# Packed 64-row query/key tiles with keys laid out by DMA, and TensorE's selector and output projection placed behind the attention sums

### What does this kernel compute?

```python
xw = window_partition(layernorm(x))          # 64 windows of 7 x 7 = 49 tokens per image
q, k, v = xw @ qkv_w.T + qkv_b               # C = 64, 8 heads of 8
attn = q @ k.T * HD ** -0.5 + rpb            # + mask in the shifted block
attn = softmax(attn)
o = (attn @ v) @ proj_w.T + proj_b
x = x + window_reverse(o)
```

### What does the change do?

Queries and keys of both images are made by two matmuls of 64 rows each into banks 0 and 1 (image 0's columns are query then key, image 1's key then query) and kept in one tile `qk`. The projection for strip s+2 is made in the last step of strip s. For every strip but the first, 16 small DMAs on the SP queue lay the keys into key blocks that were cleared once; for the first strip VectorE makes them with 8 products of 64 partitions. The values are projected by matmuls of 64 rows and 32 columns into banks 2 and 3, and the tile of the values has a section for each image. In TensorE's program the selector matmuls and the output projection stand behind the value sums of the same step.

```diff
-TW = {"q": 0, "k": 128, "v": 256, "w1": 384, "p": 384 + FF}
+TW = {"qk": 0, "v": P, "w1": 384, "p": 384 + FF}
@@ tiles
-            qsb = sbt("qsb", [P, 2, STRIP + 16])
-            ksb = sbt("ksb", [P, STRIP])
+            qk = sbt("qk", [P, 2, 2, STRIP + 16])
-            vb = sbt("vb", [P, 2, NW * VSTEP])
+            vb = sbt("vb", [P, 2, 2, NW * VSTEP])
@@ cleared at the start
-                    for m in (qsb[:, :, :], prob[:, :, :, :], vb[:, :, :]):
+                    for m in (kbd[:, :, :, :], qk[:, :, :, :], prob[:, :, :, :], vb[:, :, :, :]):
@@ when
                 def queries_in(i):
-                    return i // PAIR + 1 if i % PAIR == 1 and i // PAIR + 1 < NW else None
-
-                def keys_in(i):
-                    return i // PAIR + 1 if i % PAIR == 0 and i // PAIR + 1 < NW else None
+                    s = 1 if i == 0 else i // PAIR + 2 if i % PAIR == PAIR - 1 else NW
+                    return s if s < NW else None
+                def copied(s):
+                    n = NW // 2 if s % 2 else NW // 2 - 1
+                    return 16 * 2 * HEADS * (it * n + (s + 1) // 2)
@@ TensorE
                     def queries_of(s):
                         pe.wait_ge(s_xn, norms * CH + s + 1)
-                        pe.matmul(banks[0][:, 0:STRIP], tw[:, it, TW["q"]:TW["q"] + P],
-                                  XN[:, s * STRIP:(s + 1) * STRIP], start=True, stop=True).then_inc(sa["q"], 1)
-                    def keys_of(s):
...
+                        for m in range(2):
+                            rows = slice(m * C, (m + 1) * C)
+                            last = pe.matmul(banks[m][:, 0:STRIP], tw[rows, it, TW["qk"]:TW["qk"] + P],
+                                             XN[rows, s * STRIP:(s + 1) * STRIP], start=True, stop=True)
+                        last.then_inc(sa["qk"], 1)
                     def values_of(s):
...
-                            for e in range(2):
-                                last = pe.matmul(banks[2][e * C:(e + 1) * C, n * C:(n + 1) * C], XN[:, w:w + C],
-                                                 tw[:, it, TW["v"] + e * C:TW["v"] + (e + 1) * C],
-                                                 start=True, stop=True)
+                            for m in range(2):
+                                rows = slice(m * C, (m + 1) * C)
+                                for e in range(2):
+                                    a = TW["v"] + e * QUAD
+                                    last = pe.matmul(banks[2 + m][e * C:(e + 1) * C, n * QUAD:(n + 1) * QUAD],
+                                                     XN[rows, w:w + C], tw[rows, it, a:a + QUAD],
+                                                     start=True, stop=True)
@@ TensorE, scores of a strip's first step
-                                pe.wait_ge(sa["kbd"], at("kbd", HALF * NW, HALF * s + HALF - 1))
-                                pe.wait_ge(sa["qev"], at("qev", NW, s))
+                                if s:
+                                    pe.wait_ge(s_kd[s % 2], copied(s))
+                                else:
+                                    pe.wait_ge(sa["kbd"], HEADS * (it + 1))
+                                pe.wait_ge(sa["qkev"], at("qkev", 2 * NW, 2 * s + 1))
@@ TensorE: these two move from ahead of the value sums to behind them
                         s = behind(i, 2 * PAIR)
                         if s is not None:
                             pe.wait_ge(sa["rcp"], at("rcp", NW, s))
                             for p in range(PAIR):
                                 last = pe.matmul(pair_bank(s)[:, p * 2 * WIN:(p + 1) * 2 * WIN], pick[:, p, :], rcp[:, :],
                                                  start=True, stop=True)
                             last.then_inc(sa["bc"], 1)
                         s = behind(i, 2 * PAIR + 1)
                         if s is not None:
                             pe.wait_ge(sa["nrm"], at("nrm", NW, s))
                             pe.matmul(pair_bank(s)[:, 0:STRIP], tw[:, it, TW["p"]:TW["p"] + P], osb[:, :],
                                       start=True, stop=True).then_inc(sa["pj"], 1)
@@ ScalarE
+                        for m in range(2):
+                            act.activation(qk[:, s % 2, m, 0:STRIP], banks[m][:, 0:STRIP], ACT.Identity,
+                                           bias=tv[:, it, TV["qk"] + m:TV["qk"] + m + 1]).then_inc(sa["qkev"], 1)
@@ VectorE
-                    key_blocks(0, range(HALF))
+                    for m in range(2):
+                        dve.wait_ge(sa["qkev"], at("qkev", 2 * NW, m))
+                        to, rows = slice(m * C, (m + 1) * C), slice((1 - m) * C, (2 - m) * C)
+                        for h in range(HALF):
+                            dve.tensor_scalar(kbd[to, 0, h, :], qk[rows, 0, m, 0:STRIP], headmask[rows, h:h + 1], None,
+                                              ALU.mult).then_inc(sa["kbd"], 1)
...
-                        if queries_in(i) is not None:
-                            key_blocks(queries_in(i), range(0, HALF // 2))
-                        if values_in(i) is not None:
-                            key_blocks(values_in(i), range(HALF // 2, HALF))
@@ SyncE
+                @block.sync
+                def _(sp):
+                    if it == 0:
+                        sp.wait_ge(s_tc, 4)
+                    for s in range(1, NW):
+                        sp.wait_ge(sa["qkev"], at("qkev", 2 * NW, 2 * s + 1))
+                        if s >= 2:
+                            sp.wait_ge(sa["s"], at("s", NI, PAIR * (s - 1) - 1))
+                        for m in range(2):
+                            for b in range(HEADS):
+                                h, to, a = b % HALF, m * C + b * HD, (1 - m) * C + b * HD
+                                sp.dma_start(kbd[to:to + HD, s % 2, h, :], qk[a:a + HD, s % 2, m, 0:STRIP])\
+                                    .then_inc(s_kd[s % 2], 16)
```

More of the change, by code:

```diff
@@ L51 @@
 SLOT_N = SLOT_AT + QUAD
-VIMG = HALF * QUAD + QUAD // 2
-VSTEP = 2 * VIMG
+VSTEP = HALF * QUAD
 SEQ = TOK + 1
@@ L72 @@
 QSCALE = float(HD) ** -0.5
-TW = {"q": 0, "k": 128, "v": 256, "w1": 384, "p": 384 + FF}
+TW = {"qk": 0, "v": P, "w1": 384, "p": 384 + FF}
 TW["w2"] = TW["p"] + P
 TW_N = TW["w2"] + FF
-TV = {"g1": 0, "b1": 1, "g2": 3, "b2": 4, "p": 6, "f2": 7, "q": 8, "k": 9, "v": 10, "f1": 11}
+TV = {"g1": 0, "b1": 1, "g2": 3, "b2": 4, "p": 6, "f2": 7, "qk": 8, "v": 10, "f1": 11}
 TV_N = 13
@@ L460, in vit_tower @@
             sa = {n: sem("att_" + n) for n in (
-                "q", "k", "qev", "kev", "kbd", "v", "s", "add", "max", "sub", "exp", "t", "tev", "vev", "av",
+                "qk", "qkev", "kbd", "v", "s", "add", "max", "sub", "exp", "t", "tev", "vev", "av",
                 "rcp", "oev", "bc", "nrm", "pb", "pbev", "pj", "pev")}
+            s_kd = [sem(f"att_key_blocks_copied_{n}") for n in range(2)]
             s_res = {n: sem(f"att_residual_{n}") for n in (0, SHIFT)}
@@ L566, in _ @@
                 def _(pool):
-                    for m in (qsb[:, :, :], prob[:, :, :, :], vb[:, :, :]):
+                    for m in (kbd[:, :, :, :], qk[:, :, :, :], prob[:, :, :, :], vb[:, :, :, :]):
                         pool.memset(m, 0.0).then_inc(s_tc, 1)
-                    pool.wait_ge(s_tc, 3)
+                    pool.wait_ge(s_tc, 4)
                 def stored(e, k):
@@ L677, in queries_in, with values @@
                 def queries_in(i):
-                    return i // PAIR + 1 if i % PAIR == 1 and i // PAIR + 1 < NW else None
-                def keys_in(i):
-                    return i // PAIR + 1 if i % PAIR == 0 and i // PAIR + 1 < NW else None
+                    s = 1 if i == 0 else i // PAIR + 2 if i % PAIR == PAIR - 1 else NW
+                    return s if s < NW else None
+                def values(s):
+                    return vb[:, s % 2, :, :].rearrange("p m x -> p (m x)")
+                def copied(s):
+                    n = NW // 2 if s % 2 else NW // 2 - 1
+                    return 16 * 2 * HEADS * (it * n + (s + 1) // 2)
                 def values_in(i):
@@ L693, in queries_of @@
                         pe.wait_ge(s_xn, norms * CH + s + 1)
-                        pe.matmul(banks[0][:, 0:STRIP], tw[:, it, TW["q"]:TW["q"] + P],
-                                  XN[:, s * STRIP:(s + 1) * STRIP], start=True, stop=True).then_inc(sa["q"], 1)
-                    def keys_of(s):
-                        pe.wait_ge(s_xn, norms * CH + s + 1)
-                        pe.matmul(banks[1][:, 0:STRIP], tw[:, it, TW["k"]:TW["k"] + P],
-                                  XN[:, s * STRIP:(s + 1) * STRIP], start=True, stop=True).then_inc(sa["k"], 1)
+                        for m in range(2):
[3 more added lines that the diff above has]
+                        last.then_inc(sa["qk"], 1)
                     def values_of(s):
@@ L717, in _ @@
                     queries_of(0)
-                    keys_of(0)
```

(57 more changed lines are left out.)

### What does the profiler show before the change?

How to read it: one execution, slowest core, us unless ns; L and a number is a source line. 1 busy time by engine, 2 the same in 40 slices (tenths; PEclk the granted TensorE clock), 3 DMA queues, 4 the chain that set the end, 5 groups by cost and what they waited for, 6 DMA issues and landing times.

```text
span 880.6 us, 20890 instructions; the slowest of 8 cores (877.3 to 880.6 us)
## 1 busy us (share of the span) xinstructions
PE 784.6 (89%) x8447; PEld 460.6 (52%) x8447; DVE 528.1 (60%) x867; ACT 565.1 (64%) x1092; POOL 281.0 (32%) x272
## 2 busy tenths in 40 slices
PE   6978999889789999898999899989999897899994
PEld 3446666633466666344854574466348433534432
DVE  4567878734678786347582675558265746363332
ACT  1556666668466666665777677766767776366662
POOL 3144444401345444112420070024005200255663
PEclk9969999999699999999999999999999998799998
DMA  4050000000000000001000000000000000354883
GB/s 92 5 187 3 2 3 3 3 1 1 1 4 2 3 3 3 1 1 50 1 1 1 1 2 0 1 2 1 1 1 1 0 1 1 90 120 102 151 137 78
DMA packets 28325, 23.40 MB, mean 27 GB/s; under 512 B 18037, under 2 KB 26869, under 8 KB 28070
## 3 DMA queue, kind: packets, MB, share of 16 engines
q1 hardware_dynamic: 27838, 21.97, 11.7%
q10 hardware_dynamic: 392, 0.09, 0.0%
HBM read 20.08 MB, written 1.81 MB: 25 GB/s over the span
## 4 chain that ended last, share of the span: by engine, by line
PE 66%; DVE 16%; ACT 8%; issue 5%; POOL 1%; DMA 1%; POOLq 0%; DVEq 0%; SPq 0%; ACTq 0%
PE psum L235 8%; PE psum L396 8%; PE psum L387 7%; DVE ssb L913 5%; PE psum L1645 4%; PE psum L1654 4%; PE psum L1219 3%; DVE Y L892 3%; PE psum L756 3%; PE psum L1230 3%; PE psum L733 3%; PE psum L1133 2%; PE psum L1208 2%; PE psum L1350 2%; PE psum L764 2%
## 5 line engine op out<-in xcount | busy, mean ns | idle before, releaser
L946 POOL TENSOR_TENSOR ssb<-ssb,smax 128x784 f32<-128x784 f32 x64 | 99.2, 1549 | 131.5 <-DVE smax L917 131.5
L235 PE MATMUL psum<-KS,spread 128*128 128x396 f32 (+1 forms) x240 | 99.5, 539 | 8.0 <-ACT KS L248 2.7
L254 ACT ACTIVATE rs<-psum,rows 128x396 f32<-128x396 f32 (+1 forms) x128 | 74.3, 590 | 49.5 <-PE psum L235 45.5
L1712 ACT ACTIVATE hid<-psum,mv 128x396 f32<-128x396 f32 x128 | 65.2, 591 | 35.0 <-PE psum L1645 35.0
L1310 POOL TENSOR_TENSOR qs<-raw,qm 99x512 f32<-99x512 f32 x16 | 17.2, 1077 | 204.9 <-DVE qm L1280 204.9
L1733 DVE SCALAR_TENSOR_TENSOR pos<-psum,mv,KS 128x396 f32<-128x396 f32 x64 | 40.0, 629 | 69.7 <-PE psum L1654 52.0
L387 PE MATMUL psum<-XN,w1p 64*128 64x396 f32 (+1 forms) x384 | 75.8, 519 | 5.8 <-ACT hid L416 3.5
L416 ACT ACTIVATE hid<-psum,lv 128x396 f32<-128x396 f32 x128 | 63.3, 609 | 21.8 <-PE psum L387 21.7
L235 PEld LDWEIGHTS psum<-KS,spread 128*128 128x128 f32 x240 | 43.7, 199 | 57.7 <-issue 16.1
L1747 POOL TENSOR_TENSOR pos<-pos 128x396 f32<-128x396 f32 x56 | 57.4, 1024 | 39.1 <-DVE pos L1733 34.7
L733 PE MATMUL psum<-ident,prob 113*128 113x113 f32 x512 | 65.2, 272 | 5.2 <-ACT prob L855 5.1
(11 more groups left out here) (217 smaller groups left out, 1559.8 us busy)
## 6 DMA issues: line engine op xcount, KB each, us to landing
KS<-moe_weights SPq DMA_DIRECT2D x128, 99.0 KB, 4.4
lw<-in_lin_w SPq DMA_DIRECT2D x4, 512.0 KB, 9.5
pos<-in_positions SPq DMA_DIRECT2D x1, 1584.0 KB, 10.0
out<-raw SPq DMA_DIRECT2D x14, 99.0 KB
tw<-in_tok_w SPq DMA_DIRECT2D x2, 512.0 KB, 4.5
rel<-in_rpb_rev SPq DMA_DIRECT2D x49, 3.1 KB, 2.5
mw<-in_moe_w SPq DMA_DIRECT2D x1, 520.0 KB
w1f<-in_moe_w SPq DMA_DIRECT2D x1, 512.0 KB
```

What stands on the lines that cost most here:

```text
L235: pe.matmul(banks[var_banks[k % NV]][:, 0:width], spread[:, :], square_of(k), start=True, stop=True).then_inc(s_var, 1)
L254: act.activation(rs[:, (it * CH + k) % RS, 0:width], banks[var_banks[k % NV]][:, 0:width], ACT.Abs_reciprocal_sqrt, bias=eps).then_inc(s_r ...
L946: pool.tensor_tensor(ssb[:, i % 3, :, :], ssb[:, i % 3, :, :], smax[:, i % 3, :].unsqueeze(2).broadcast_to([P, U, WIN]), ALU.subtract).the ...
L1712: act.activation(hid[:, i % 8, :], banks[UP[i % 4]][:, 0:CW], ACT.Gelu, bias=mv[:, MV["f1"] + e:MV["f1"] + e + 1]).then_inc(sm["gelu"], 1)
```

### How long did it take before?

| | |
|---|---|
| median of 3 runs | 884.84 us (883.81 to 964.74) |
| profiled execution | 882.4 us, its span 880.6 us |
| busy share PE, DVE, ACT, POOL | 89%, 60%, 64%, 32% |
| add of the bias (L913), first and last start, block 1 | 51.0 and 168.0 us |
| the same, block 2 | 225.3 and 343.2 us |
| VectorE max (L917), mean | 970 ns |
| GpSimd subtract (L946), median | 1502 ns |
| ScalarE exponential (L855), mean | 877 ns |
| key block product (L892), min, median, max | 404, 542, 1670 ns |
| one step's transposes (L733 x8), scores (L756 x16) | 0.94, 0.59 us |
| one step's value sums (L792 x32) and probability sums (L799 x16) | 0.56, 0.52 us |
| one strip's value projection (L707 x32), its two evictions (L833) | 1.15, 1.19 us |
| eviction of the queries (L814) or of the keys (L821) | 0.59 us |

### What was expected?

No one engine bounds the two window attentions; each step is a serial loop. Saving 0.95 us over sixteen strips gives 15 us; less the first strips' longer products (1.3 us, twice), net -12.5 us: 872.5 us, range 864 to 882.

### Faster or slower?

The kernel now needs 0.66% less time.

The changed kernel takes 878.26 us (median of 5 runs, 877.6 to 879.95) against 884.81 us: a ratio of 0.9934, 95% interval 0.9923 to 0.9946. It is faster by 0.66%, a little less than half of the 1.4% that was forecast (872.5 us), and inside the range. The profiled execution has a span of 876.5 us on its slowest core.

The account below looks back on a forecast made before the run.

Parts of the forecast that it names:

- the sign: Whole kernel: net 12.5 us faster; chances 0.20 faster by over 2%, 0.72 within 2%, 0.08 slower.
- the next add waits for them: Two of a strip's four steps: the add waits for VectorE's two key block products (2.00 us), so a step lasts 3.89 us.
- The half-row forecast: Query/key projection: two 64-row matmuls side by side cost about one full matmul of 0.93 us.
- The values' projection: Step with the values: doubled matmul count on half rows and half columns, left at 1.15 us.
- The length of a strip: Four steps in a window attention: 4.15 + 3.8 + 6.15 = 14.1 us, 0.95 us less than before.
- the values' step: Step of a strip that projects the values: stays serial, 4.15 us in the sum.
- the query/key step: Step with the query/key projection and both evictions: 1.0 + 0.95 + 1.2 + 0.65 = 3.8 us.
- the other two: A strip's remaining two steps, without the values' or query/key projection: 6.15 us together, set by the longer loop.
- the loop add, max, subtract, exponential, transposes, scores, add: Closed every second step of the attentions: 0.97 + 0.97 + 1.5 + 0.88 + 0.95 + 0.6 plus small gaps, 6.15 us.
- The number of strips: Both window attentions, eight strips each: 0.95 us saved in all sixteen strips, 15 us.
- The start: First strip of each attention: eight 64-partition products instead of four taking 1.91 us; some 1.3 us shows, twice.
- the forecast's way to slower: Sixteen key copies a strip: at 1 us each, scores wait about 4 us a strip, about 935 us; chance of slower 0.08.

### Why was the prediction right about the sign and wrong about the size and the cause?

**What gave the gain.** Placing the selector matmuls and the output projection behind the value sums. Done alone in the kernel before, it gave 880.7 us, a ratio of 0.9935 (0.9914 to 0.9956), against 0.9934 (0.9923 to 0.9946) for the whole change; and the whole change without it took exactly as long as the kernel before (0.9999, 0.9988 to 1.0009). In the kernel before, TensorE waited 0.31 us for VectorE's reciprocal with the value sums behind it, and with the order alone the selector's step went from 4.40 to 3.86 us. In the changed kernel the reciprocal is early, and the order still saves 0.15 us in each of two steps. This fits one change of TensorE's tile shape fewer in a step; no run shows it by itself. The reorder is not the only thing that shortens a strip: a strip took 15.1 us before, 14.5 with the order alone, 14.6 with the packed tiles and copied keys alone, and 14.3 with both. So the two gains overlap. And what the packed tiles and copied keys alone took off the two attentions, 4.9 us, was lost beside them: the first add came 2.2 us later and the stretch between the attentions was 2.7 us longer.

**The step that failed: "the next add waits for them".** The prediction read, from the chain of waits, that VectorE's key products set the length of the step they stood in (3.89 us). With these products left out of the kernel before, the time was the same (0.9993, 0.9983 to 1.0004) and the step was still 3.89 us. TensorE had its scores ready within 0.1 us of the products' end, because it also had a projection, the sums, an output projection and the transposes to do in that step. The prediction never added up TensorE's work in that step.

**Where the packed tiles and copied keys went.** They do save: the selector's step loses the key projection and comes to 3.20 us, the output projection's loses the query projection and comes to 2.97 us. But the step that was plain, at 2.57 us, now holds the projection and two evictions one behind the other (0.95 and 1.07 us in the chain) and takes 3.90 us, so that 1.33 us of the saving is given back in each strip. What is left over the order alone is 14.49 - 14.33 = 0.16 us a strip, and the longer start of the attentions, with eight products in 3.57 us instead of four in 1.91, uses most of that up.

**The half-row forecast** held: the two 64-row matmuls take 0.93 us, and with 128 rows each the kernel took 891.8 us. The values' projection, with twice the matmuls, stayed at 1.13 us against 1.15, as assumed.

**The length of a strip** was forecast at 14.1 us from three numbers: the values' step 4.15 (measured 4.26; it was 4.25 before), the query/key step 3.8 (3.90), the other two 6.15 (6.17). So it came to 14.33 us, and the gain of a strip to 0.8 us instead of 0.95. That the last number is met is partly luck. The forecast had these two steps follow the loop add, max, subtract, exponential, transposes, scores, add, once the products were gone. That loop does take 6.17 us in the changed kernel, and the transposes' weight load waits 0.39 us for the exponential. But TensorE's own work in the two steps is as long within 0.3 us. With the order put back they took 6.46 us, and before, with both projections in them, 8.3 us with the products or without. With VectorE's products added to the changed kernel they took 7.0 us. So most of the fall, from 8.3 to 7.0 us, came from what TensorE lost and from the order, and only the last 0.85 us needed the products gone.

**The number of strips** is the term of the sum that was mis-sized, and the larger part of the miss. The gain of 0.95 us was taken sixteen times. But only the five strips in the middle of each attention have this shape: those 20 steps went from 75.6 to 71.6 us, -4.0 us (first attention, median of the cores). The first six steps run partly at the lower clock and hold an additional query/key projection: 24.95 to 24.74 us; the stretch at the lower clock there grew from 13.7 us (median of the cores) to 17.1 us on every core. The last five have no projections to lose: 16.61 to 16.53 us. So an attention gained 4.25 and 4.03 us, 8.3 us together, where 15 us were forecast.

**The start** was forecast at 1.3 us more, twice. The first add came 2.0 us later in the first attention (medians of the cores, with the cores' own scatter of about 1 us in it). From the last add of the first attention to the first of the second it was only 0.3 us more (57.34 to 57.62 us), though the products there are longer too (3.62 instead of 1.91 us); between the attentions seven of eight cores had 3.4 us at the lower clock before and one of eight after the change, which hides part of it. Halving the products of the first strips gave back 1.4 us at most, not clear of noise: more of the steps behind then ran at the lower clock (on one core the fourth took 4.92 instead of 4.08 us).

**The copies**, sixteen small DMAs a strip and the forecast's way to slower, did not bind: 0.625 us for each issue, 10 us of the strip's 14.3.

**Still open.** With the order put back the changed kernel lost 2.4 us between the attentions as well. There all eight cores had 6.8 us at the lower clock (1.2 GHz), while in the changed kernel seven of the eight kept the full clock (2.4 GHz). In the kernel before, seven cores had 3.4 us of it, and with the order alone six cores had 3.4 and two 6.8 us. Why the clock dips there in one kernel and not in the other was not tried, so how much of the 2.4 us belongs to the order itself is not shown.

### What carries over to other kernels?

When a chain of waits names an engine, look at what the engine behind it still had to do: if both were ready within 0.1 us, taking away the work of one gives nothing. That holds for the chain of the changed kernel too, which named TensorE alone where ScalarE's exponential came only 0.3 us earlier. Add up the work of every engine in each kind of step, not in the mean, and count how many steps of that kind there are, with the first and the last ones apart. Work that is not urgent belongs behind the urgent work of the same engine; that costs no instruction, and here it gave alone as much as the whole change. A relief that is worth nothing in one timetable can be needed in the next: VectorE's products were free in the old one and cost 10 us in the new one, which took 891.2 us with them.

### What did the runs show of the hardware that was not expected?

- A VectorE product of 64 partitions and 392 columns takes as long as one of 128 partitions: 3.57 us for eight against 1.91 us for four.
- A weight load of TensorE directly behind the 32x64 score tiles started 0.28 us late, for a full 128x128 tile as for 128x32 tiles. One for 128x32 tiles started 0.56 us late behind the output projection of 392 columns, but not late behind the selector's matmuls of 98 columns. A full one behind 128x32 tiles was not delayed.
- Two VectorE key products beside a busy GpSimd took 2.00 us; the shortest single one took 404 ns. In the kernel before they were free all the same, as TensorE was ready only 0.1 us earlier.
- 64 matmul instructions of 64 rows and 32 columns took 1.13 us, and 32 of 128 rows and 64 columns 1.15 us.
